# First expert layer: shared tiles first in each half, one top-k round ahead of the steps, no copies of the kept values, the seam of the halves spread over the steps

### Which function is being tuned?

```python
# learned graph: keep the 76 largest similarities of each row (k = int(256 * 0.3)); adj_raw is the normalised x
def _L0_xattn_ref(h, adj_raw, Wq, Wk, gamma_raw):
    ...
    sim = jnp.einsum('bhnd,bhmd->bnm', Q, K) / (jnp.sqrt(jnp.float32(d)) * H)
    threshold = jax.lax.top_k(sim, k)[0][:, :, -1:]
    A_learned = jax.nn.sigmoid(sim) * (sim >= threshold)
    A_learned = (A_learned + jnp.swapaxes(A_learned, -1, -2)) * 0.5
    gamma = jax.nn.sigmoid(gamma_raw)
    return (1.0 - gamma) * adj_raw + gamma * A_learned

# expert layer: 8 experts of width 176, all computed, two kept by the combine weights, a shared one of width 352
def _L0_ffn_ref(hidden_states, gate_weight, gate_up_weights, down_weights, shared_gate_up, shared_down):
    ...
    scores = jax.nn.softmax(x @ gate_weight.T, axis=-1)
    topk_w, topk_idx = jax.lax.top_k(scores, 2)
    combine = jnp.zeros((T, E), x.dtype).at[jnp.arange(T)[:, None], topk_idx].add(topk_w)
    gu = jnp.einsum('th,efh->tef', x, gate_up_weights)
    act = jax.nn.silu(gu[..., :F]) * gu[..., F:]
    y = jnp.einsum('tef,te,ehf->th', act, combine, down_weights)
    sgu = x @ shared_gate_up.T
    y = y + (jax.nn.silu(sgu[:, :Fs]) * sgu[:, Fs:]) @ shared_down.T

x = x + jnp.tanh(g_xattn[0]) * _L0_xattn_ref(ctx_512, _layernorm(x), ...)
x = x + jnp.tanh(g_ffn[0]) * _L0_ffn_ref(_layernorm(x), ...)
```

### What does the change do?

Each half now begins with the 3 shared tiles, whose product takes no routing row, and the layout of the weights follows. The rows of the first half are made in steps 0 and 1 and are waited for ahead of step 2's product, those of the second half in steps 16 and 17. One of the ten top-k rounds runs ahead of step 0, the other nine in steps 0 to 8, without the copy of the least kept value; the last one replaces nothing. Threshold, update and norm of the second half move one step earlier, the transposes and logits into the last steps of the first half; there the last down product comes ahead of the next gate-up. The low part of the product stays on GpSimd to the end of the first half. The two first query projections come at the end of the steps. The layer is written out, with no loops. The hunks left out hold the threshold, which now reads `best` for every tile, and the layout of the weights.

```diff
-N0 = R0 + (FS0 + P - 1) // P
+NSH = (FS0 + P - 1) // P
+N0 = R0 + NSH
...
-            kept = lsb("kept", [P, NT // 2])
...
-        def route0(r, dve, seq):
+        def route0_shift(r, dve, seq):
             ts = r.ts
             dve.wait_ge(r.logit, r.hf + 1)
             seq.link(nc.vector.tensor_reduce(rmax[:, ts], r.lg, AX_X, ALU.max))
             nc.vector.tensor_tensor(sel[:, ts, 0:E0], r.lg, wide(rmax[:, ts], E0), ALU.subtract).then_inc(r.shift, 1)
+        def route0_choose(r, dve, seq):
...
-        def rows_pe(r, pe):
+        def comb_pe(r, pe):
...
+        def rows_pe(r, pe):
...
-        def rows_act(r, act, between=lambda: None):
+        def comb_act(r, act):
             act.wait_ge(r.cT, r.hf + 1)
             nc.scalar.activation(combT[:, r.hf * 512:(r.hf + 1) * 512], bank[r.cbank][0:E0, :],
                                  ACT.Copy).then_inc(r.cTc, 1)
-            between()
+        def rows_act(r, act):
...
-        route = [[Router(0, 0, n_ffn0[0], 5, 6, 5), Router(0, 1, n_ffn0[1], 7, 6, 7)],
+        route = [[Router(0, 0, n_ffn0[0], 5, 6, 7), Router(0, 1, n_ffn0[1], 7, 6, 7)],
...
-                elif not st.loop and st.e >= R0:
+                elif not st.loop and st.e < NSH:
...
-                return self.layer == 0 and st.c < rounds
+                return self.layer == 0 and st.c < N0 - 1
...
-            def prog_pe(self, pe, hooks):
+            def prog_pe(self, pe, hooks, mid, before_turn):
                 def body(st):
+                    turn = not st.loop and st.c == self.n - 1
+                    if turn:
+                        self.pe_down(pe, st)
+                        before_turn()
                     self.gateup(pe, st.plus(1))
+                    if not st.loop and st.c in mid:
+                        mid[st.c]()
                     if self.layer == 0 and not st.loop and st.e == 0:
                         self.clear_sum(pe, st.hf)
-                    self.pe_down(pe, st)
+                    if not turn:
...
+                        self.pe_down(pe, st)
...
                 self.run(dve, body, hooks)
+                before_sum()
                 self.add_sum(dve, 1)
...
-        ffn0 = Ffn(0, N0, ((1, 8), (3, 6)))
+        ffn0 = Ffn(0, N0, ((0, 0), (0, 0)))
...
-                ffn0.prog_pool(pool, {N0 + 3: lambda: first_low_parts(0), 2 * N0 - 5: lambda: first_low_parts(1)})
+                ffn0.prog_pool(pool, {N0 + 4: lambda: first_low_parts(0), 2 * N0 - 4: lambda: first_low_parts(1)})
...
                 pe.wait_ge(s_ksl, 1)
                 ffn0.gateup(pe, ffn0_first)
+                route[0][0].pe_turn_logits(pe)
                 fold(6)
                 fold(7)
-                rows_pe(route[0][0], pe)
-                pe.wait_ge(s_fcp, 7 * NPAIR)
+                pe.wait_ge(s_fcp, 7 * (NPAIR - 1) + KD)
+                def first_comb():
+                    pe.wait_ge(s_fcp, 7 * NPAIR)
+                    comb_pe(route[0][0], pe)
...
-                ffn0.prog_pe(pe, {N0 - 3: transposed_second_half, N0 - 1: route_second_half,
-                                  N0: lambda: rows_pe(route[0][1], pe),
-                                  N0 + 3: lambda: n_att[0].pe_transpose(pe), 2 * N0 - 4: first_q_step,
-                                  2 * N0 - 3: lambda: q_step(0, 0, 1, 7)})
+                ffn0.prog_pe(pe, {1: lambda: rows_pe(route[0][0], pe),
+                                  N0 - 4: transposed_second_half,
+                                  N0 + 3: lambda: rows_pe(route[0][1], pe),
+                                  2 * N0 - 5: lambda: n_att[0].pe_transpose(pe)},
+                             {0: first_comb, N0 - 2: lambda: n_ffn0[1].pe_transpose(pe),
+                              N0 - 1: lambda: route[0][1].pe_turn_logits(pe),
+                              N0 + 2: lambda: comb_pe(route[0][1], pe), 2 * N0 - 2: first_q_step},
+                             lambda: route[0][1].pe_logits(pe))
+                q_step(0, 0, 1, 7)
...
+                ffn0.act_silu(act, ffn0_first)
                 route0_act(route[0][0], act)
+                ffn0.act_high(act, ffn0_first)
                 fold_out(NPAIR - 2)
                 fold_out(NPAIR - 1)
-                rows_act(route[0][0], act, lambda: ffn0.act_silu(act, ffn0_first))
-                ffn0.act_high(act, ffn0_first)
...
+                def second_rows():
+                    comb_act(route[0][1], act)
+                    rows_act(route[0][1], act)
+                def norm_second_half():
+                    n_ffn0[1].act_high(act)
+                    route[0][1].act_logits(act)
+                ffn0.prog_act(act, {1: lambda: rows_act(route[0][0], act),
+                                    N0 - 3: lambda: n_ffn0[1].act_root(act),                                     N0 - 1: norm_second_half,
+                                    N0: lambda: route0_act(route[0][1], act),
+                                    N0 + 3: lambda: n_att[0].act_root(act), N0 + 4: lambda: first_high_parts(0),
+                                    2 * N0 - 5: lambda: n_att[0].act_high(act),
+                                    2 * N0 - 4: lambda: first_high_parts(1)},
+                              {0: lambda: comb_act(route[0][0], act), N0 + 2: second_rows})
...
-                route0(route[0][0], dve, seq)
-                dve.wait_ge(route[0][0].rowc, 1)
                 ffn0.hidden(dve, ffn0_first)
+                route0_shift(route[0][0], dve, seq)
                 ffn0.low(dve, nc.vector, ffn0_first)
+                route0_choose(route[0][0], dve, seq)
                 dve.wait_ge(s_left, NT // 2)
...
+                def find_eight(r):
+                    if r:
+                        dve.wait_ge(s_rep, r * HN)
+                    for t in range(HN, NT):
+                        nc.vector.max(best[:, t, :], left[:, t, :]).then_inc(s_top, 1)
+                def take_eight(r):
+                    dve.wait_ge(s_top, r * HN + HN)
+                    for t in range(HN, NT):
+                        nc.vector.match_replace(left[:, t, :], best[:, t, :], left[:, t, :], NEG).then_inc(s_rep, 1)
                 def topk_round(st, part):
-                    if st.c >= rounds:
-                        return
-                    if part == 0 and (st.loop or st.k):
-                        dve.wait_ge(s_rep, st.k * HN)
-                    for t in range(HN, NT):
-                        if part == 1:
-                            nc.vector.max(best[:, t, :], left[:, t, :]).then_inc(s_top, 1)
-                    if part == 1:
-                        dve.wait_ge(s_top, st.k * HN + HN)
-                        nc.vector.tensor_copy(kept[:], best[:, HN:NT, kth]).then_inc(s_kept, 1)
-                        for t in range(HN, NT):
-                            nc.vector.match_replace(left[:, t, :], best[:, t, :], left[:, t, :],
-                                                    NEG).then_inc(s_rep, 1)
+                    if part == 1 and st.c < rounds - 1:
+                        find_eight(st.k + 1)
+                        if st.loop or st.c < rounds - 2:
+                            take_eight(st.k + 1)
                 def threshold_second_half():
-                    dve.wait_ge(s_rep, rounds * HN)
-                    dve.wait_ge(s_kept, rounds)
+                    dve.wait_ge(s_top, rounds * HN)
...
-                def route_second_half():
+                def low_second_half():
                     n_ffn0[1].low(dve)
-                    route0(route[0][1], dve, seq)
-                    dve.wait_ge(route[0][1].rowc, 2)
+                    ffn0.add_sum(dve, 0)
                 def norm_first_half():
                     dve.wait_ge(ffn0.acc, 1)
                     n_att[0].stats(seq)
+                def second_rows():
+                    norm_first_half()
+                    dve.wait_ge(route[0][1].rowc, 2)
...
-                ffn0.prog_dve(dve, {N0 - 4: threshold_second_half, N0 - 3: update_second_half,
-                                    N0 - 2: lambda: n_ffn0[1].scale(dve, seq), N0 - 1: route_second_half,
-                                    N0: lambda: ffn0.add_sum(dve, 0), N0 + 1: norm_first_half, N0 + 2: lambda: n_att[0].scale(dve, seq),
-                                    N0 + 3: lambda: n_att[0].low(dve), 2 * N0 - 4: first_cos_sin,
-                                    2 * N0 - 3: lambda: cos_sin(0, 1, 7)}, topk_round)
+                find_eight(0)
+                take_eight(0)
+                ffn0.prog_dve(dve, {2: lambda: dve.wait_ge(route[0][0].rowc, 1),
+                                    N0 - 5: threshold_second_half, N0 - 4: update_second_half,
+                                    N0 - 3: lambda: n_ffn0[1].scale(dve, seq), N0 - 1: low_second_half,
+                                    N0: lambda: route0_shift(route[0][1], dve, seq), N0 + 1: lambda: route0_choose(route[0][1], dve, seq),
+                                    N0 + 2: second_rows, N0 + 3: lambda: n_att[0].scale(dve, seq),
```

(51 more changed lines are left out.)

### What did one profiled run look like?

The page is one execution under the profiler, slowest core; times in us unless marked ns, Lnnn a source line. Parts: engine busy times, 40 slices in busy tenths (PEclk is TensorE's granted clock), DMA queues, the critical chain, the costliest instruction groups (busy, mean ns, idle before and its releaser), DMA issues.

```text
span 609.2 us, 9266 instructions
## 1 busy us (share of the span) xinstructions
PE 529.5 (87%) x2762; PEld 381.6 (63%) x2762; DVE 423.0 (69%) x1122; ACT 289.9 (48%) x751; POOL 152.2 (25%) x150
## 2 busy tenths in 40 slices
PE   7787999987889998999999999999999866489980
PEld 3564687765578884566766666666666535368860
DVE  5898379996475547786868686868786886942324
ACT  3744543334545543363746455555545753135540
POOL 1032356652236532010100000000100003715660
PEclk9969989998799999999999999999999997779995
DMA  8669212221222219614141413212000900234416
GB/s 248 224 209 319 107 52 79 77 77 53 77 79 79 77 36 317 209 35 165 36 164 34 146 52 99 99 59 105 0 1 1 431 2 34 88 106 124 137 60 207
DMA packets 41872, 68.59 MB, mean 113 GB/s; under 512 B 4387, under 2 KB 31981, under 8 KB 41584
## 3 DMA queue, kind: packets, MB, share of 16 engines
q1 hardware_dynamic: 39584, 63.99, 32.3%
q0 software_dynamic: 2256, 4.20, 2.2%
HBM read 40.65 MB, written 29.49 MB: 115 GB/s over the span
## 4 chain that ended last, share of the span: by engine, by line
PE 61%; DVE 13%; issue 8%; POOL 6%; ACT 6%; DMA 3%; SPq 0%; DVEq 0%; POOLq 0%; ACTq 0%
PE bank L1342 10%; PE bank L1360 9%; PE bank L741 9%; PE bank L1393 5%; PE bank L1383 5%; PE bank L1404 4%; POOL y_rows L876 4%; PE bank L766 3%; DVE left L1727 3%; PE bank L1374 3%; DVE best L1722 2%; POOL xn_slots L870 2%; PE bank L1375 2%; PE bank L1241 2%; PE bank L1250 2%
## 5 line engine op out<-in xcount | busy, mean ns | idle before, releaser
L1547 ACT ACTIVATE silu<-bank,negm 128x256 f32<-128x256 f32 x128 | 59.5, 474 | 32.4 <-DVE negm L1774 32.2
L1555 ACT ACTIVATE probsT<-bank 128x512 f32<-128x512 f32 x64 | 38.3, 599 | 66.2 <-PE bank L1383 66.2
L1360 PE MATMUL bank<-qr,att_w_raw 128*64 128x512 f32 (+1 forms) x192 | 61.9, 605 | 1.6 <-issue 1.6
L1215 POOL TENSOR_TENSOR att_w_l<-att_w_raw,att_w_h 128x384 fp32r<-128x384 f32 x16 | 16.1, 1014 | 183.2 <-ACT att_w_h L1571 183.2
L663 POOL TENSOR_TENSOR ffn_w_l<-ffn_raw,ffn_w_h 128x512 fp32r<-128x512 f32 x30 | 38.9, 1297 | 66.5 <-ACT ffn_w_h L675 54.4
L687 ACT ACTIVATE hid_h<-hid 128x512 fp32r<-128x512 f32 x30 | 18.9, 631 | 69.8 <-DVE hid L702 47.7
L1774 DVE TENSOR_REDUCE negm<-bank 128x2 f32<-128x512 f32 x64 | 43.9, 686 | 5.9 <-PE bank L1375 4.9
L1782 DVE TENSOR_SCALAR hid<-silu,rden 128x256 f32<-128x256 f32 x128 | 45.2, 395 | 2.3
L1383 PEld LDWEIGHTS bank<-ident,hid 128*128 128x128 f32 x256 | 28.7, 140 | 26.8 <-issue 19.2
L1788 DVE SCALAR_TENSOR_TENSOR x<-bank,tg,x 128x512 f32<-128x512 f32 x32 | 23.8, 744 | 30.1 <-PE bank L1404 30.1
L1383 PE MATMUL bank<-ident,hid 128*128 128x128 f32 x256 | 40.0, 279 | 4.6 <-ACT probsT L1555 2.1
(11 more groups left out here) (225 smaller groups left out, 1275.2 us busy)
## 6 DMA issues: line engine op xcount, KB each, us to landing
xn_slots<-blank SPq DMA_DIRECT2D x8, 2048.0 KB, 8.4
ffn_raw<-in_w_ffn SPq DMA_DIRECT2D x30, 256.0 KB, 2.7
pair_w<-in_pair_w SPq DMA_DIRECT2D x8, 768.0 KB, 5.9
moe_w<-in_w_moe SPq DMA_DIRECT2D x1, 6144.0 KB, 17.8
folds<-att_w_raw SPq DMA_DIRECT2D x6, 896.0 KB, 8.2
att_w_raw<-folds SPq DMA_DIRECT2D x12, 384.0 KB, 3.3
moe_x<-xn_slots SPq DMA_DIRECT2D x31, 128.0 KB
ffn_raw<-in_w_ffn SPq DMA_DIRECT2D x30, 128.0 KB, 2.3
```

The source lines that it names most:

```text
L1360: last = nc.tensor.matmul(bank[2][cols, :], g_of(w_raw[b], 2 * j + w)[:, cols], qr[n % JT][:, w, :], start=(first and w == 0), stop=(not f ...
L1547: last = nc.scalar.activation(ex[u % 2][:, h, :], bank[4 + u % 2][:, h * S:(h + 1) * S], ACT.Exp, bias=negm[:, u % 2, h:h + 1], accum_out= ...
```

### What were the times without the change?

| | before |
|---|---|
| time, median of 3 runs | 614.27 us (612.1 to 614.34) |
| the profiled execution | 611.38 us, its span 609.2 us |
| TensorE busy over the span | 529.5 us (87%) |
| VectorE | 423.0 us (69%) |
| ScalarE | 289.9 us (48%) |
| GpSimd | 152.2 us (25%) |
| mean granted TensorE clock | 0.947 |
| TensorE busy, 76 to 128 us | 49.38 of 52 us; VectorE 47.21 |
| TensorE busy, 128 to 150 us | 15.86 of 22 us, clock 0.98 |
| TensorE busy, 150 to 190 us | 34.59 of 40 us, clock 0.89 |
| TensorE busy, 190 to 228 us | 37.60 of 38 us, clock 1.00 |

### What was expected?

Where the change acts, TensorE was taken as the floor, with the other engines making it wait. Start and top-k 12 us, seam 10, end 3 sum to 25; less 2 for collisions, 23 us: 591 us, range 584 to 601.

### Did it help?

Change in run time: -2.7%.

The changed kernel takes 596.23 us (median of 4 runs, 595.19 to 597.82) where the kernel before takes 613.76 us (612.1 to 614.34): ratio 0.9726, interval 0.9689 to 0.9763, 17.5 us less. The prediction was 591 us with a range of 584 to 601 us.

The account below looks back on a forecast made before the run.

Parts of the forecast that it names:

- 6 us at the start: Second tile's gate-up, no longer behind the routing rows, starts about 3.5 us earlier and takes 2.8 us, not 5.43: 6 us.
- 6 for the rounds: Top-k steps without the copy take about 4.5 us, three of ten TensorE's 4.24: 0.7 us times nine, 6 us.
- 10 at the seam: Four tiles between the halves, 33.7 us against a 17 us floor; 6.5 us left for transposes, logits, one wait: 10 us gained.
- 3 at the end: One query projection fills the wait before the last down product, the other follows it; norm's transposes find input ready: 3 us.
- less 2: Taken off for new VectorE collisions around the seam: stats, choose, scale beside 1.4 us of products, 2 us.
- An undisturbed step costs 4.24 us of TensorE: Floor of a step where the change acts: TensorE's 4.24 us, against 5.16 us for steps with a top-k round.
- The way named for a slower end: Unlooped steps make engines wait for instructions, 0.8 us in each of 28, then half clock: 618 us; slower 0.03.
- The later stages do not change: The attention and expert stages behind the changed layer should take the same time as before.

### Why was the prediction right, and which of its steps failed?

The forecast was 23 us less, 591 us; measured were 17.5 us less, 596.2 us, inside its range. The main cause is that TensorE waits less and is slowed less in the first expert layer: counted from the router's first matmul to the transposes for the attention behind the layer, 176.9 us became 160.7. Its idle time there fell from 19.1 to 9.7 us, its busy time from 157.7 to 151.1 us. Put back alone, the old start gives back 2.9 us of that, the copies of the kept values 3.3 us, the old seam between the halves 1.2 us; the three together give back 8.0 us, half of it. Of the other half 5.35 us are busy time of TensorE, most of it from matmuls that no longer ran at 1.2 GHz. Moving one top-k round out of the steps is worth nothing (160.5 us with all ten inside), and the order of the tiles by itself nothing either (143.6 against 143.9 us from tile 2 on, with the three put back).

The forecast's terms were 6 us at the start, 6 for the rounds, 10 at the seam and 3 at the end, less 2: 23. Measured from gate-up to gate-up they are 5.1 (to tile 2), 6.5 (to tile 12), 7.7 (to tile 16) and a loss of 3.2 (to the transposes): 16.1. Point by point:

- *An undisturbed step costs 4.24 us of TensorE.* Right: 4.22 us after. The way named for a slower end was that the written-out steps would make the engines wait for their instructions, 0.8 us a step. No run shows that price, and no such wait came: these steps took no longer than before.
- *The second gate-up starts 3.5 us earlier and takes 2.8 us instead of 5.43: 6 us.* Right: it started 4.2 us earlier and took 3.0 us, its end came 6.5 us earlier counted from the router. But 1.1 us of it is the matmul for the routing rows, which only moved into the next step. With the old start put back alone this gate-up ended 5.3 us later and the layer 2.9 us later.
- *A step with a top-k round falls from 5.16 to 4.5 us, 6 us over the rounds.* The step is right, 4.55 us, and so is the term: from the end of tile 2's gate-up to that of tile 12's the layer took 53.99 us before and 47.44 after. The reason behind it is right only in part. The forecast took the whole copy of 0.71 us off the step; with the copies put back a step took 4.96 us, so they are worth 0.41 us of it, and with the wait for the replaced values ahead of the product again as well it took 5.08. The forecast also counted nine steps, where in the kernel before only six took 5.1 to 5.2 us, one 4.8 and two 4.2 us. That the term came out so near is partly luck. The threshold worked against it: its four operations took 3.64 us in place of 1.77, with GpSimd now at work beside most of them. In the kernel before and after, VectorE:

```profile
132.39 1.77 DVE L1671 SCALAR_TENSOR_TENSOR adj<-sim,kept,sig 128x256 f32<-128x256 f32 x4
```

```profile
114.91 3.64 DVE L1692 SCALAR_TENSOR_TENSOR adj<-sim,best,sig 128x256 f32<-128x256 f32 x4
```

- *The seam gains 10 us, with the norm, the logits and the rows spread under other steps.* This step failed: it set no cost for the steps that receive the work. From tile 12 to tile 16 the layer gained 7.7 us. With the old seam put back alone, tile 16 came 5.6 us later, but the stretch from there to the transposes took 61.7 us instead of 66.1: 4.3 of the 5.6 us were a loan, the layer ended only 1.2 us later, and the kernel took 595.2 us, no more than the changed one. The other 2.1 of the 7.7 us stayed with the old seam. They go with the clock, which no term of the forecast held: the gate-up of tile 14, which took 5.46 us before, ran in 3.06 us there. Before, and with the start, the copies and the seam all put back, in the chain of waits:

```profile
153.94 5.38 PE bank L741 x12
```

```profile
147.49 2.99 PE bank L750 x12
```

- *The end gains 3 us.* This step failed too. From tile 16 to the transposes the layer took 62.8 us before and 66.1 after, 3.2 us lost. Of that, 4.3 us are the seam's work, as said: the rows of the second half (1.7 us of TensorE) and the waits and slow matmuls around them. The end's own moves gained only 1.1 us (61.7 against 62.8 us), and with them put back the stretch was 1.1 us longer. The prediction saw that the transposes no longer wait for the scaled values (1.74 us before) and took the wait for gone. The four us of root and scaling on VectorE, and the two table loads on ScalarE around the root, still stand ahead of a product, and that product now made TensorE wait 2.51 us and run the next gate-up at part of its clock (4.19 us for 2.96); with the old seam put back the wait was still there, 2.16 us. With root and scaling moved behind the product, this wait vanished, a wait of 2.10 us and a slow gate-up of 4.34 us came one step later, and 0.4 us were gained of 4.4.
- *2 us off for collisions of VectorE around the seam.* The right kind of loss, at a third of its size: the end missed its term by 6.2 us.
- *The later stages do not change.* They took 375.9 us against 373.7 in the profiled runs, in a spread of 374.1 to 377.7 over the other kernels, in which they are the same.

8.1 us of the 16.1 are tied to no single part. Of these 5.35 are TensorE's busy time, for the same matmuls: before, the gate-up of tile 14 took 5.46 us, and in the changed kernel and all eight variants at most 3.3. From the mean granted clock of the stretches one can estimate that TensorE stood at 1.2 GHz for about 17 us of the layer before, and for about 7 us in the changed kernel and in the one with the three parts put back. About 0.7 us come from the wait for the replaced values, which no longer stands ahead of the product, and about 1.1 us from the moved norm work and query projections behind tile 16. The rest was not isolated. How much of the clock's part belongs to the change and how much to the one profiled run of the kernel before stays open too, as no second trace of that kernel was compared.

### What carries over to other kernels?

Work that is moved out of one wait is paid for where it lands: count the busy time of every engine in the steps that receive it, as here a block of 4 us on VectorE stalled a step of 4.24 us in both places where it was put. To see a part of 1 to 3 us, align the traces at the first instruction of the stage, not at the span's start, and compare place by place; where two kernels differ, look at the granted clock of that stretch first. An early gain (5.6 us at tile 16) is a gain only if it is still there at the end of the stage (1.2 us).

### What did the runs show of the hardware?

VectorE's scaling of four 128x256 tiles took 1.87 us while GpSimd ran one short subtraction (0.7 us) beside it, and 3.45 us while GpSimd subtracted weights for 3 us of them. The four threshold operations took 1.77 us with GpSimd busy for their first 0.3 us, and 3.64 us with it busy for 3 us of them. The Trainium skill, "SBUF — State Buffer", section "Who interferes with whom", says that the two engines share one pair of ports, and that they contend for it when VectorE runs an instruction in a two-port mode, which tensor_scalar can enter, or one with two inputs from that memory while GpSimd reads it. The traces agree: VectorE's work took longer where more of GpSimd's subtractions ran beside it.

The clock of TensorE was no fixed property of a schedule. The kernel before, unchanged, took 609.4 us in a run with a mean granted clock of 0.949 and 618.2 us in one with 0.930. In the changed kernel and in the run with the routed tiles first, the router's first matmul follows the same wait of 2.20 us; in the one the gate-up behind it ran at 2.4 GHz (2.95 us), in the other mostly at 1.2 GHz (5.16 us). The changed kernel:

```profile
58.46 0.64 PE L382 MATMUL bank<-xT_h,rg_h 128*8 128x512 f32 x2 [2.20 <-DVE xT_l L347]
...
59.39 0.62 PE L382 MATMUL bank<-xT_l,rg_h 128*8 128x512 f32 x2
```

With the routed tiles first (and start, copies and seam put back):

```profile
58.43 0.63 PE L383 MATMUL bank<-xT_h,rg_h 128*8 128x512 f32 x2 [2.20 <-DVE xT_l L348]
...
59.36 1.01 PE L383 MATMUL bank<-xT_l,rg_h 128*8 128x512 f32 x2
```

In the second the clock falls within the router's matmuls. The Trainium skill, "TensorE: Matmul & The Clock Gate", section "What's actually happening", says that the number of matmuls that run slow at the start of a kernel differs between runs of one kernel; that fits, though this place is not the start, and here the two kernels are not the same. A single trace can so be more than 2 us off at each such place (5.16 against 2.95 us here).
